# Delta-rule layer with a quantised FFN on eight cores: 129-column outputs, another order of the first weight loads, and another order of the loads between the two FFN passes

### Which function is being tuned?

```
xn = layernorm(x)                            # x: 8 x 2048 x 2048
q, k, v = xn @ Wq, xn @ Wk, xn @ Wv          # 16 heads of 128; rope on q and k
pq, pk = elu(q) + 1, elu(k) + 1
beta = clip(sigmoid(xn @ Wg + bg), 0.8, 0.9995)
S = S * beta + pk (outer) v;  z = z * beta + pk          # step by step, per head
y = (pq @ S) / (sum(pq * z) + 1e-6)
s = y @ Wo + bo
gate = silu(xn @ ((wq_gate - 128) * s_gate).T)           # 5632 x 2048, int32 codes
up   = xn @ ((wq_up - 128) * s_up).T
f    = (gate * up) @ ((wq_down - 128) * s_down).T
out  = x + s * silu(f)
```

### What does the change do?

Three parts. In the recurrence the value tile `vb` has 129 columns a head, the last of them the gates' column, and one matmul of 129 columns gives numerator and divisor; heads 0 to 2 go to one PSUM bank, head 3 to another, so VectorE forms the divisors and the outputs in two operations each and copies the column into `vb`. At the start GpSimd queues the weights of both first head groups but the second v without waiting, x's second tile no longer waits for the first k weights, x's third and fourth wait for q's weights in place of v's, and TensorE projects k and q of unit 1 ahead of v of unit 0. Between the FFN passes two of the next gate weight blocks are queued after the last of down's, not at the tenth and twelfth row block, and the 16 pieces of x go two in every three output tiles (tiles 4 to 26) in place of one in each of tiles 4 to 19.

```diff
@@ -97,7 +97,7 @@
 
     qb = work("qb", 128, 512, BF16, 1024)
     kb = [work(f"kb{i}", 128, 512, BF16, 1024) for i in range(2)]
-    vb = [work(f"vb{i}", 128, 512, BF16, 1024) for i in range(2)]
+    vb = [work(f"vb{i}", 128, HG * 129, BF16, HG * 129 * 2) for i in range(2)]
     qkT = work("qkT", 128, 1024, BF16, 2048)
     Am = work("Am", 128, 512, BF16, 1024)
     yb = Am
@@ -220,6 +220,10 @@
         def heads(t):
             return t[:].rearrange("p (h j) -> p h j", h=HG)
 
+        def head_out(h):
+
+            return pb[7][:, 256:385] if h == 3 else pb[5][:, h * 129:(h + 1) * 129]
+
         def halves(t):
             return t[:].rearrange("p (h x j) -> p h x j", h=HG, x=2)
 
@@ -268,9 +272,10 @@
                 e.dma_start(wgb[:], wg_h).then_inc(wg_in, 16)
                 weights(0, "k", 0)
                 e.iota(t1k[:, 0:128], pattern=[[1, 128]], channel_multiplier=-1, **kw).then_inc(iota_done, 1)
-                e.wait_ge(x_in[1], 16)
                 weights(1, "q", 0)
                 weights(2, "v", 0)
+                weights(3, "k", 1)
+                weights(4, "q", 1)
                 for w in range(NU + 2):
                     if w == 3:
                         e.wait_ge(xn_act, 4)
@@ -288,10 +293,6 @@
                         e.tensor_tensor(t1k[:], t1k[:], t2k[:], ALU.add).then_inc(k_add, 1)
                         e.wait_ge(q_rot, w + 1)
                         e.tensor_tensor(t1q[:], t1q[:], t2q[:], ALU.add).then_inc(q_add, 1)
-                    if w == 1:
-                        e.wait_ge(x_in[1], 32)
-                        weights(3, "k", 1)
-                        weights(4, "q", 1)
 
                     if w in (27, 31):
                         o = 0 if w == 27 else 3
@@ -324,14 +325,14 @@
                     ffn_weights(m)
                 for tp in range(2):
                     if tp:
+
+                        ffn_weights(NB + 1)
+                        ffn_weights(NB + 2)
                         e.wait_ge(down_mm, 2 * DT - 2)
                         for m in (NB, *range(NB + 3, 2 * NB)):
                             ffn_weights(m)
                     for dt in range(DT):
                         d = tp * DT + dt
-
-                        if tp == 0 and dt in (10, 12):
-                            ffn_weights(NB + dt // 2 - 4)
                         for hf in range(2):
 
                             if dt == 0:
@@ -364,9 +365,9 @@
                 e.dma_start(bg_sb[:], bg_h).then_inc(bg_in, 16)
                 rope_load(0)
                 rope_load(1)
-                e.wait_ge(w_in[0][1], 16)
                 x_load(1)
-                e.wait_ge(w_in[2][1], 16)
+
+                e.wait_ge(w_in[1][1], 16)
                 x_load(2)
                 x_load(3)
                 for w in range(NU + 2):
@@ -413,12 +414,12 @@
                             e.dma_start(ein_s[n % 2][:], s_sp[dt, :, c0:c0 + 512]).then_inc(es_in[n % 2], 16)
                             e.dma_start(ein_x[n % 2][:], xT_h[dt * 128:(dt + 1) * 128, c0:c0 + 512]
                                         ).then_inc(ex_in[n % 2], 16)
-                        if tp == 0 and 4 <= i < 20:
+                        if tp == 0 and 3 <= i < 27 and i % 3:
 
                             if i == 4:
                                 e.wait_ge(xn_out, 16)
                                 e.wait_ge(p3_mm, NB)
-                            a = (i - 4) * LH
+                            a = ((i - 3) // 3 * 2 + i % 3 - 1) * LH
                             e.dma_start(xr[:, a:a + LH], xn_sp[:, a:a + LH]).then_inc(xr_in, 16)
                         if i:
                             dt, c0 = (i - 1) // 2, tp * LH + (i - 1) % 2 * 512
@@ -528,26 +529,21 @@
                     e.wait_ge(masked, u + 1)
                     if c < NC - 1:
                         for h in range(HG):
-                            e.matmul(pb[7][:, 264 + h:265 + h], kb[u % 2][:, h * 128:(h + 1) * 128],
+                            e.matmul(pb[7][:, 388 + h:389 + h], kb[u % 2][:, h * 128:(h + 1) * 128],
                                      ainv_b[:, a0 + h:a0 + h + 1], start=True, stop=True)
                     for h in range(HG):
-                        q = qkT[:, h * 128:(h + 1) * 128]
-                        a = Am[:, h * 128:(h + 1) * 128]
+
                         if c:
-                            e.matmul(pb[7][:, 256 + h:257 + h], q, S[:, h * 129 + 128:h * 129 + 129],
+                            e.matmul(head_out(h), qkT[:, h * 128:(h + 1) * 128], S[:, h * 129:(h + 1) * 129],
                                      start=True, stop=False)
-                            e.matmul(pb[5][:, h * 128:(h + 1) * 128], q, S[:, h * 129:h * 129 + 128],
-                                     start=True, stop=False)
-                        e.matmul(pb[7][:, 256 + h:257 + h], a, ainv_b[:, a0 + h:a0 + h + 1],
-                                 start=(c == 0), stop=True)
-                        mm = e.matmul(pb[5][:, h * 128:(h + 1) * 128], a, vb[u % 2][:, h * 128:(h + 1) * 128],
+                        mm = e.matmul(head_out(h), Am[:, h * 128:(h + 1) * 128], vb[u % 2][:, h * 129:(h + 1) * 129],
                                       start=(c == 0), stop=True)
                     mm.then_inc(numer_mm, 1)
                     if c == NC - 1:
                         return
                     for h in range(HG):
                         mm = e.matmul(pb[6][:, h * 128:(h + 1) * 128], kb[u % 2][:, h * 128:(h + 1) * 128],
-                                      vb[u % 2][:, h * 128:(h + 1) * 128], start=True, stop=True)
+                                      vb[u % 2][:, h * 129:h * 129 + 128], start=True, stop=True)
                     mm.then_inc(state_mm, 1)
 
                 def out_proj(dt, tb, k0, k1):
@@ -574,8 +570,14 @@
                     if k1 == KT:
                         mm.then_inc(wo_mm, 1)
 
+                def project_ahead():
+
+                    e.wait_ge(xnT_act, 4)
+                    project(1, "k")
+                    project(1, "q")
+
                 for w in range(-1, NU + 2):
-                    if 0 <= w < NU:
+                    if 0 <= w < NU and w != 1:
                         if SEQ[w][0] == 0:
                             e.wait_ge(xnT_act, 2 * (SEQ[w][1] + 1))
                         project(w, "k")
@@ -596,6 +598,8 @@
                         transpose_x(t, w)
                     for t in at_step(w - 1):
                         decays(t, w)
+                    if w == 0:
+                        project_ahead()
                     if 0 <= w < NU:
                         project(w, "v")
                     if w == NU:
@@ -747,7 +751,8 @@
                     if u >= 2:
                         e.wait_ge(numer_mm, u - 1)
                         e.wait_ge(state_mm, n_state(u - 2))
-                    e.tensor_tensor(heads(vb[u % 2]), heads(pb[2]),
+                    e.tensor_copy(heads(vb[u % 2])[:, :, 128:129], ainv[:, a0:a0 + HG][:, :, None])
+                    e.tensor_tensor(heads(vb[u % 2])[:, :, 0:128], heads(pb[2]),
                                     ainv[:, a0:a0 + HG][:, :, None].broadcast_to([128, HG, 128]), ALU.mult
                                     ).then_inc(v_fin, 1)
 
@@ -763,11 +768,14 @@
                     g, c = SEQ[u]
                     a0 = c * H + g * HG
                     e.wait_ge(numer_mm, u + 1)
-                    e.scalar_tensor_tensor(out=dens[:], in0=ainv[:, a0:a0 + HG], scalar=ATT_EPS,
-                                           in1=pb[7][:, 256:260], op0=ALU.mult, op1=ALU.add).then_inc(den_ve, 1)
+                    o3 = pb[5][:, 0:387].rearrange("p (h j) -> p h j", j=129)
+                    e.scalar_tensor_tensor(out=dens[:, 0:3][:, :, None], in0=ainv[:, a0:a0 + 3][:, :, None],
+                                           scalar=ATT_EPS, in1=o3[:, :, 128:129], op0=ALU.mult, op1=ALU.add)
+                    e.scalar_tensor_tensor(out=dens[:, 3:4], in0=ainv[:, a0 + 3:a0 + 4], scalar=ATT_EPS,
+                                           in1=pb[7][:, 384:385], op0=ALU.mult, op1=ALU.add).then_inc(den_ve, 1)
                     s3 = S_f[g % 2][:].rearrange("p (h j) -> p h j", j=129)
                     ac = aC[:, a0:a0 + HG][:, :, None]
-                    dz = pb[7][:, 264:268].rearrange("p (h j) -> p h j", j=1)
+                    dz = pb[7][:, 388:392].rearrange("p (h j) -> p h j", j=1)
                     z3 = s3[:, :, 128:129]
                     if c < NC - 1:
                         if before(u) >= 0:
@@ -779,7 +787,9 @@
                     e.wait_ge(den_ve, 2 * u + 1)
                     e.reciprocal(rden[:], dens[:]).then_inc(den_ve, 1)
                     e.wait_ge(den_ve, 2 * u + 2)
-                    e.tensor_tensor(heads(yb), heads(pb[5]), rden[:, :, None].broadcast_to([128, HG, 128]),
+                    e.tensor_tensor(heads(yb)[:, 0:3, :], o3[:, :, 0:128],
```

(4 more changed lines are left out.)

### What did one profiled run look like?

One profiled execution on the slowest core, in us unless ns is written; L12 is line 12 of the kernel. 1 busy time (PEld: TensorE's weight loads), 2 busy tenths in 40 slices (PEclk: granted clock), 3 DMA queues, 4 the chain that ended last, 5 costly groups with the idle time before them and its releaser, 6 DMA issues.

```text
span 2817.6 us, 42653 instructions; the slowest of 8 cores (2789.8 to 2817.6 us)
## 1 busy us (share of the span) xinstructions
PE 2734.9 (97%) x14896; PEld 1310.6 (47%) x14896; DVE 1436.2 (51%) x2511; ACT 959.4 (34%) x1035; POOL 324.0 (11%) x382
## 2 busy tenths in 40 slices
PE   4999999999999999999999999979999999999999
PEld 2555555555555444444444444434444444444444
DVE  2666666666665000666666642213667666652222
ACT  2555554333333113444444410001444444420000
POOL 0222222322222000000000000000000000000000
PEclk8999999999999999999999999989999999999999
DMA  7611115601122542444444469987444544558875
GB/s 153 132 58 43 58 42 107 108 22 74 44 74 41 139 118 92 96 84 87 90 90 90 84 113 169 195 159 155 75 85 88 90 90 87 88 103 160 167 156 124
DMA packets 75840, 283.91 MB, mean 101 GB/s; under 512 B 8816, under 2 KB 17136, under 8 KB 57072
## 3 DMA queue, kind: packets, MB, share of 16 engines
q0 software_dynamic: 27792, 172.04, 35.2%
q1 hardware_dynamic: 47840, 109.13, 13.7%
HBM read 409.14 MB, written 44.04 MB: 161 GB/s over the span
## 4 chain that ended last, share of the span: by engine, by line
PE 84%; DMA 8%; DVE 3%; issue 2%; ACT 1%; SPq 0%; POOL 0%; DVEq 0%; ACTq 0%; POOLq 0%
PE pb L632 38%; PE pb L446 18%; PE pb L665 16%; PE pb L572 8%; DMA ein_x<-xT 4%; DMA wsl<-wv 2%; DVE bnst L675 1%; DMA wsl<-wk 1%; DMA ein_s<-s_sp 1%; PE pb L543 1%; PE pb L509 1%; PE pb L539 1%; PE pb L457 0%; PE pb L480 0%; PE pb L489 0%
## 5 line engine op out<-in xcount | busy, mean ns | idle before, releaser
L446 PE MATMUL pb<-wsl,xnT 128*128 128x512 bf16 x3072 | 704.1, 383 | 23.1 <-DMA wsl<-wq 16.2
L665 PE MATMUL pb<-gu,wdb 128*128 128x512 bf16 x2816 | 611.4, 380 | 19.1 <-DVE wdb L905 19.1
L889 DVE TENSOR_TENSOR gset<-pb,gset 128x512 f32<-128x512 f32 x616 | 422.7, 686 | 379.8 <-PE pb L632 349.5
L446 PEld LDWEIGHTS pb<-wsl,xnT 128*128 128x128 f16 x3072 | 293.6, 98 | 348.9 <-issue 36.8
L665 PEld LDWEIGHTS pb<-gu,wdb 128*128 128x128 bf16 x2816 | 275.8, 98 | 354.3 <-issue 24.9
L632 PE MATMUL pb<-xnT,wsum 128*128 128x512 f16 x1408 | 332.6, 379 | 0.0
L1041 ACT ACTIVATE raw<-raw,nzero 128x4096 f16<-128x4096 f16 x88 | 325.4, 3698 | 9.4 <-DMA raw<-wgu 9.4
L632 PE MATMUL pb<-xnT,raw 128*128 128x512 f16 x1408 | 318.3, 379 | 0.0
L632 PE MATMUL pb<-xt,raw 128*128 128x512 f16 x1408 | 318.3, 379 | 0.0
L1097 ACT ACTIVATE eg<-pb,sd_sb 128x512 f32<-128x512 f32 x64 | 44.0, 687 | 591.7 <-PE pb L665 591.7
L949 DVE TENSOR_TENSOR eg<-eg,ein_s 128x512 f32<-128x512 f32 x64 | 44.3, 691 | 393.6 <-ACT eg L1097 320.5
(11 more groups left out here) (107 smaller groups left out, 2409.0 us busy)
## 6 DMA issues: line engine op xcount, KB each, us to landing
raw<-wgu POOLq DMA_DIRECT2D x88, 1024.0 KB, 9.1
wdb<-wd POOLq DMA_DIRECT2D x64, 704.0 KB, 11.4
xb<-x SPq DMA_DIRECT2D x16, 1024.0 KB, 5.0
s_sp<-sst SPq DMA_DIRECT2D x16, 1024.0 KB, 8.3
ein_s<-s_sp SPq DMA_DIRECT2D x64, 256.0 KB, 10.2
ein_x<-xT SPq DMA_DIRECT2D x64, 256.0 KB, 10.1
yT<-eg SPq DMA_DIRECT2D x64, 256.0 KB, 9.0
wsl<-wk POOLq DMA_DIRECT2D x8, 1024.0 KB, 15.8
```

What stands on the lines that cost most here:

```text
L446: mm = e.matmul(pb[i][:], xcols(k, c), wsl[slot][:, k * 512:(k + 1) * 512], start=(k == 0), stop=(k == KT - 1))
L665: mm = e.matmul(pb[e_slot(n) % 8][:], wdb[dt % 2][:, k * 128:(k + 1) * 128], gu[:, a:a + 512], start=(k == 0), stop=(k == FKT - 1))
L889: e.tensor_tensor(etiles(m)[new][:], prod(m, p)[:], etiles(m)[i][:], ALU.add).then_inc(signal, 1)
```

### How long did it take before?

| what | value |
|---|---|
| time, median of three runs | 2822.41 us (2810.03 to 2961.36) |
| the profiled execution: time, span | 2818.93 us, 2817.6 us |
| TensorE busy | 2734.9 us (97%) |
| VectorE, ScalarE, GpSimd busy | 51%, 34%, 11% |
| chain that ended last, share of TensorE | 84% |
| ... by line: L632 (gate and up), L446 (projections), L665 (down), L572 (out_proj) | 38%, 18%, 16%, 8% |
| TensorE in 0 to 30 us: busy, granted clock | 8.96 us, 1.00 |
| TensorE in 1860 to 1864 us: busy, granted clock | 4.00 us, 0.50 |
| longest wait of TensorE: L665 for VectorE's `wdb` (L905) | 17.6 us |
| ... of L480 for `xnb`; of L446 for `wq` | 16.9 us; 12.8 us |

### Faster or slower?

The edit hardly moved the run time (-0.48%).

The changed kernel took 2805.8 us (median of seven runs, 2792.58 to 2899.59) against 2814.68 us before; the ratio is 0.9952, 95% interval 0.993 to 0.9973, or some 13 us. Measured again beside one of the experiments, the same kernel's ratio was 0.9913 (0.9885 to 0.9941), some 24 us.

What follows compares the result with a forecast made beforehand. TensorE was taken to bound the kernel nearly everywhere (97% busy). Gains of about 12 us (columns), 12 us (between the passes) and 5 us (start) made 29 us off some 2817 us: 2788 us, range 2768 to 2810 us.

Steps and rivals of the forecast that it cites:

- Columns: Recurrence: two matmuls of 129 columns a head replace four, saving 0.05 us a head, about 12 us over 60 units.
- nothing charged for VectorE's three more operations a unit: Recurrence: VectorE is half idle and TensorE hardly waits for it, so three small operations a unit cost nothing.
- The price of a single column: Recurrence: one head's four matmuls, two of a single column, take 0.16 us; four of 128 columns take 0.22 us.
- Between the passes: Between the FFN passes: gate blocks behind down's weights remove about 19 us, some 7 us return, net 12 us.
- the long wait: First down stage: gate weights on full DMA engines stop TensorE for 17.6 us, then 4 us at half clock; this goes.
- a new wait: Second pass's first product: three 1 MB blocks crowd into down's last two row blocks, some 7 us of wait.
- Start: Kernel start: two projections of unit 1 fill TensorE's hole, 7 us, less some 3 us of delay; gain about 5 us.
- The delay of v's weights: Kernel start: x's tiles share the queue time with v's weights and delay them by some 3 us.

### Why was the prediction right, and where its terms were off?

**The cause of the outcome.** Three parts shortened TensorE's time by about as much each, and each gave back a part of what it saved. Alone, the new order of the first loads and projections gave a ratio of 0.9972; the part between the passes 0.9983; the 129 columns and the part between the passes together 0.996, so the columns some 0.23%. By medians that is 5, 4 and 6 us. The whole gave 0.9952 in the first comparison and 0.9913 when it was measured again, 13 and 24 us; the forecast of 29 us off lies above both. The forecast time of 2788 us is 0.6% from the measured 2805.8, and the range of 2768 to 2810, wide enough for a gain of 7 us too, held it.

**Columns: mechanism right, the term twice too large.** The forecast was 0.05 us a head, 0.2 us a unit and some 12 us over 60 units, and nothing charged for VectorE's three more operations a unit. The saving on TensorE is as forecast: a head's matmuls take 0.11 us from start to start in place of 0.16. The step that failed is that VectorE "is half idle there and TensorE hardly waits for it, so I charge nothing". The saving reached the end only in the units after the 26th, most of them 12.04 us in place of 12.23, 6.6 us in all; in the first 26, in every second of which a tile of x is still being normalised, it was nil: two units take 28.4 us before and after. In the unit with the tile, VectorE's work on q, its statistics, outputs and scale lead in one line to ScalarE's normalised tile and its tile of transposed q and k, and TensorE waits 0.8 us for that tile either way. On core 1 this line takes 13.6 us where it took 13.4, and so takes back the 0.2 us by which TensorE's part of the pair became shorter. That is read from the timelines; no run left the three operations out. TensorE's wait for the outputs, in the same units, rose from 1.6 to 4.8 us in total. VectorE's busy share of 51% is that of the whole program; from 100 to 480 us it was busy for 252 of 380 us before (core 1), 66%, and even that hides a unit in which it has no slack. The price of a single column, read here as 0.025 us beside 0.055 us for 128 columns, was right. The Trainium skill, "TensorE: Matmul & The Clock Gate", section "Back-to-back issue gap", gives about 25 ns as the least spacing of matmuls up to 64 columns, and the trace agrees.

**Between the passes: both halves of the mechanism held, the size belongs to one core.** The forecast was that the gate blocks on a full queue make the long wait (17.6 us, and half clock after it), that it goes, and that the blocks crowded at the end make a new wait of some 7 us: 12 us net. Moving the gate blocks alone gave 0.9981, spreading x's pieces alone 0.9998, so the blocks are the cause. Around the long wait an input tile that SyncE loads landed 22.3 to 34.2 us after its issue; with GpSimd's gate blocks moved away it was 7.3 to 14.9 us. The Trainium skill, "DMA: Bandwidth & Descriptors", section "Issuing engines are not separate DMA queues", says that transfers of all issuers end on the same 16 DMA engines and interleave; the trace agrees with it. The new wait measured 4.6 to 8.4 us on one core of each pair: the needed block took 20.5 us to land in place of 9.1, since the two blocks ahead of it in the queue were still on the way, and the 16 matmuls after it took 5.0 to 6.5 us in place of 3.6, the first of them at half clock (1.2 GHz). With the two blocks queued right behind the needed one and nothing else changed, that one landed in 9.2 to 11.1 us, the wait fell to at most 1.8 us and the kernel took some 5 us less (a ratio of 0.9889 beside 0.9913). What was off: the 17.6 us came from the slowest core of one execution. That core's down stage took 326.3 us; when the kernel before was run again, the later core of each pair took 315 to 319 there, and with the part alone 309 to 311 and 2 to 3 more in the next stage. On the profiled core the part was worth 13.1 us (15.8 less 2.7); on the program's slowest core, a typical 5.

**Start: right, a little small.** The forecast was 7 us from moving unit 1's k and q ahead, less 3 us by crowding, which it put at 5 us although the two make 4. The first recurrence began at 69.7 to 71.3 us in place of 74.1 to 80.5, 7.8 us earlier on the slowest core before. Some 5 us reached the end when this part stood alone, because the wait between the passes stayed and took some of it back. The delay of v's weights did not show: on the slowest core before, TensorE waited 1.4 us for them in place of 5.5. What came new there is 3.3 us for k's weights and 4.8 us for the first transposed q and k. Whether the loads' order or the projections moved ahead gave the gain was not tested.

**What the sum did not have.** On the core that was slowest before, the changes add up to 28.6 us (2817.6 to 2789.0), nearly the 29 us of the forecast. That is luck: there the start gave 7.8 us for a forecast 5, the columns 8.8 for 12, the part between the passes 13.1 for 12, and the wrong sizes cancel. The forecast also took that core's 2817 us as the time before, where the compared executions had a median of 2811.4. The program's time is that of the slowest of eight cores. In three of the six executions of the first comparison it was a core of a pair with a mean clock near 0.985; in the profiled one of them the trace shows the pair's clock granted at 0.81 for some 160 us after the start. These three took 2806 to 2809 us, the other three 2793 to 2794. In the profiled one that stretch put the two cores some 16 us behind at the output projection. No such mean clock came in the compared executions later on, of the whole change (three), of its variant with the needed block first (four), and of the kernels with the start alone or without it. Some half of the difference between the first comparison's 13 us and the repeated 24 us goes with these cores; the other half is the kernel before, whose compared executions had a median of 2811.4 us there and 2817.7 us in the repeat. What sets the stretch off, and whether the change makes it likelier, stays open.

### What carries over to other kernels?

Moving loads out of a full stretch moves their price to where they land next: put the transfer that the next stage needs first ahead of the others in the queue, which gave some 5 us here. Small work put on an engine that is half idle is free only in the units where that engine has slack; read the tightest unit, not the share over the phase. Size a wait by the slowest core of several executions, not by the one that was profiled.

### What did the runs show of the hardware?

- The granted clock of TensorE stood at 0.81, neither 1.2 nor 2.4 GHz, on cores 2 and 3 from about 72 to 233 us, while cores 0 and 1 of the same die had 1.00 from 75 us on. It came back to 1.00 while TensorE stayed busy (20.00 of the 20 us from 220 to 240 us on core 2). The Trainium skill, "TensorE: Matmul & The Clock Gate", section "Seeing it yourself", tells of a current limit of 13/16 (0.8125) that takes a whole die while three of its cores run dense matmuls; the level agrees, the extent (two cores of four) and the end while the matmuls went on do not.
- In both profiled executions of the kernel before one core of each pair was 13 to 26 us behind its neighbour (2792.1 and 2807.7 us, for one), and the later one changes from run to run. It is the one with the waits for DMA: with the part between the passes alone TensorE waits 4.6 to 6.2 us there for the gate block and 1.1 to 2.6 on the neighbour.
- Two blocks of 1 MB ahead in the queue doubled the landing time of the third, 20.5 us for 9.1; queued right behind it they left it at 9.2 to 11.1 us.
